# Expert tiles of 384 rows instead of 256, with two PSUM banks for each of two alternating chunks

## The chip, the cores and the metric

The kernel runs on one core of a Trainium2 chip (trn2), in one launch. The metric is the device time of one execution in microseconds, as the median of several runs; less is better. The profile comes from one more execution, recorded by the hardware profiler, whose own time stands beside its span below. All arithmetic is in single precision; where a matmul's operands are marked fp32r, each operand is split into a rounded high part and a low rest, and three products stand for one.

## What is computed

A block of a vision transformer. 64 images of 2 x 104 x 104 are cut into patches (13 x 13 = 169 tokens of width 128 for each image, 10816 tokens in all), pass through an attention block, and then through a mixture of eight experts of which each token takes two:

```
gate_logits = einsum('bsd,de->bse', x, Wg)          # x: layer-normed tokens
topv, topi = top_k(gate_logits, 2); w = softmax(topv)
for e in range(8):
    h = silu(x @ W[e]) * (x @ V[e])                  # 128 -> 512, twice
    y = y + gw[..., e] * (h @ W2[e])                 # 512 -> 128
```

The result is the token plus y.

## The kernel before

The attention part works on pairs of images. For each token it writes two rows into a DRAM buffer `sorted_rows`, one for each chosen expert, at the place that a running count gives: each expert has a section of CAP rows, and the rows of one expert lie one after another. A row is 128 values, the gate weight and the number of the token. When the last pair is done, SyncE writes TT padding rows behind each expert's last row (line 372), VectorE works out a table of NT tiles (lines 944 to 969: first row, expert, and what the scatter-adds have to wait for), and the expert stage runs over these tiles, NT = 21632 // 256 + 8 = 92 of TT = 256 rows. Tiles beyond the last full one take padding rows, which go to rows behind the output.

The expert stage (function `experts`) has one program for each engine, and they are tied by semaphores. For tile t with parity p:

- SyncE loads the tile's rows into `xr` (line 1166).
- TensorE transposes them, two transposes of 128 x 128 into bank 6 + p (`turn`, line 1180). ScalarE rounds the result into the high half of `xT_e` (line 1253), VectorE subtracts to get the low half (line 1284). ScalarE and VectorE likewise copy the high and the low half of the tile expert's weights into `wv` (lines 1247 and 1274).
- TensorE computes four chunks of 128 hidden features (`hidden`, line 1192). A chunk is six matmuls of 256 columns: three for the silu side (m = 0) and three for the other side (m = 1), side by side in one bank. Chunk fc has bank fc for itself, and waits until the product of the same chunk of the tile before has been taken out of it (`h_done` at 4(t-1) + fc + 1).
- ScalarE takes silu of the first half of the bank into `sil` (line 1262), VectorE multiplies it with the second half into `hid` (line 1291, "product fc"). Each product raises `h_done`, each silu raises `silu_done`.
- TensorE computes the down products of 512 to 128 (`down`, line 1204), full single precision, for two groups of 128 rows with four accumulating matmuls each, in bank 4 + p. The profile records each as two, so 16 a tile. The last raises `y_done`.
- VectorE casts the token numbers to indices (`dest`, line 1297), and scales the down result with the gate weight into `yo` (line 1299, two instructions). This raises `y_scaled`.
- GpSimd adds the scaled rows to the output in DRAM by two indirect DMAs (line 1333). Before a tile's adds it waits for earlier adds, for tiles of another expert or of padding for all of the tile before.

The order of the work is written out by hand and is the same in each step. TensorE in step t: chunk 0, chunk 1, turn of tile t + 1, down of tile t - 1 whole, chunk 2, chunk 3. ScalarE: silu 0, silu 1, copy of x and of the weights for t + 1, silu 2, silu 3. VectorE:

```
product(t, p, 0)
product(t, p, 1)
low_x(t + 1, 1 - p)
low_w(t + 1, 1 - p)
scale(t - 1, h - 1 + p, 1 - p)
meta(t + 1, h + p, 1 - p)
product(t, p, 2)
product(t, p, 3)
```

`meta` copies the gate weights and token numbers out of `xr` (line 1280). `scale` waits for `y_done` at t, that is for the down products of tile t - 1. In the attention part, lines 606 to 608 are products of the same kind (three matmuls of high and low parts) with 362 and 512 columns; line 858 subtracts over 384 columns with one operand in PSUM; line 755 multiplies a PSUM operand with a broadcast one; line 1069 is a copy of 384 columns on ScalarE; line 588 is a product ahead of which TensorE waits for VectorE in some pairs.

## Time and profile before

| | us |
|---|---|
| median of 3 runs | 1296.28 (1295.33 to 1297.19) |
| the profiled execution, as timed | 1300.08 |
| its span, first to last instruction | 1298.3 |

| engine | busy us | share of the span |
|---|---|---|
| TensorE matmul | 1152.4 | 89% |
| TensorE weight load | 964.8 | 74% |
| VectorE | 906.0 | 70% |
| ScalarE | 548.0 | 42% |
| GpSimd | 605.5 | 47% |

The granted clock of TensorE is 0.946 of full speed as a mean over the span. The expert stage begins at about 830 us and fills the rest; in the page's forty slices TensorE's digit is 9 (90% or more busy) from there on, but for the last. A busy time counts every instruction from its start to its modelled end, so a matmul's duration overlaps that of its neighbours; the spacing of matmuls has to be read from the starts in the order of time, or from the chain of work that ended last, which gives runs of them without overlap. An idle time in a row is that of the engine just before the instruction, with the event that ended it.

### The profile page before, as it was taken

To read this page: it belongs to the slowest core of one execution; us is meant where nothing else is said; L and a number is where in the kernel's file an instruction comes from. 1 tells how busy PE (TensorE), PEld (TensorE's weight loads), DVE (VectorE), ACT (ScalarE), POOL (GpSimd) and SP (SyncE) were. 2 spreads that over 40 slices of the span, in tenths; PEclk is the share of its full clock that TensorE was granted. 3 is DMA by queue.
4 is the path that set the end of the run, shared out by engine and by line. 5 is a ranking of instruction groups with operands and counts; after the bars stand their busy time and mean duration, and the time that the engine had idled before them with its cause. 6 is when DMAs were issued, how large, how long until landed. Compare 5 with 4: busy or idle time off the path is not lost.

```text
span 1298.3 us, 30866 instructions
## 1 busy us (share of the span) xinstructions
PE 1152.4 (89%) x8352; PEld 964.8 (74%) x8353; DVE 906.0 (70%) x3199; ACT 548.0 (42%) x1301; POOL 605.5 (47%) x655
## 2 busy tenths in 40 slices
PE   4679999997998997999989985499999999999994
PEld 3547666765766665766667663499999999999994
DVE  5527778776678686687787667577777777777773
ACT  1333343432433432433423333355555555555552
POOL 0001443443344442443535435367666666666664
PEclk9689999997999997998999996699999999999998
DMA  8230210201101102102101002343444434444442
GB/s 148 48 132 6 67 31 28 71 31 45 43 30 44 52 27 54 38 25 62 37 18 37 28 27 84 89 53 54 55 53 55 55 51 57 55 53 54 56 53 25
DMA packets 87664, 65.85 MB, mean 51 GB/s; under 512 B 25914, under 2 KB 79994, under 8 KB 87582
## 3 DMA queue, kind: packets, MB, share of 16 engines
q0 software_dynamic: 32704, 24.99, 13.5%
q1 hardware_dynamic: 54878, 39.83, 12.6%
q8 instruction: 44, 0.72, 0.3%
q14 instruction: 38, 0.31, 0.1%
HBM read 33.07 MB, written 31.71 MB: 50 GB/s over the span
## 4 chain that ended last, share of the span: by engine, by line
PE 63%; DVE 13%; issue 10%; POOL 6%; SPq 3%; ACT 2%; DMA 2%; POOLq 0%; DVEq 0%; ACTq 0%
PE bank L1192 20%; PE bank L1204 12%; PE bank L560 5%; PE bank L632 5%; DVE patches L755 5%; PE bank L514 4%; POOL sorted_rows L1102 3%; PE bank L619 2%; PE bank L507 2%; PE bank L625 2%; POOL rstd L1083 2%; PE bank L588 2%; DVE xtok L842 2%; DVE attn L790 2%; PE bank L606 2%
## 5 line engine op out<-in xcount | busy, mean ns | idle before, releaser
L1333 POOL DMA_INDIRECT out_rows<-yo,dest x184 | 302.1, 1642 | 168.0 <-issue 116.9
L1102 POOL DMA_INDIRECT sorted_rows<-xrow_all,sloti x192 | 191.7, 999 | 266.9 <-DVE sloti L930 220.5
L1192 PE MATMUL bank<-xT_e,wv 128*128 128x256 f32 x2208 | 289.7, 287 | 0.9 <-DVE xT_e L1284 0.9
L1192 PEld LDWEIGHTS bank<-xT_e,wv 128*128 128x128 f32 x2208 | 272.6, 190 | 1.3 <-DVE xT_e L1284 1.3
L1291 DVE TENSOR_TENSOR hid<-sil,bank 128x256 f32<-128x256 f32 x368 | 155.1, 422 | 85.2 <-ACT sil L1262 77.2
L1262 ACT ACTIVATE sil<-bank 128x256 f32<-128x256 f32 x368 | 141.6, 385 | 161.3 <-PE bank L1192 158.8
L1204 PE MATMUL bank<-w,hid 128*128 x1472 | 179.5, 275 | 1.0 <-DVE hid L1291 1.0
L1204 PEld LDWEIGHTS bank<-w,hid 128*128 128x128 f32 x1472 | 171.5, 192 | 1.2 <-issue 1.2
L1023 ACT ACTIVATE attn<-bank 128x256 f32<-128x256 f32 x128 | 49.5, 386 | 162.2 <-PE bank L608 162.2
L1247 ACT CAST wv<-wv_all 128x1024 fp32r x92 | 96.3, 1047 | 40.5 <-issue 27.3
L755 DVE TENSOR_TENSOR patches<-bank,gam 128x416 f32<-128x416 f32 (+3 forms) x160 | 103.2, 751 | 12.3 <-PE bank L457 9.3
L514 PE MATMUL bank<-patches,wct 128*128 128x338 f32 x320 | 106.0, 481 | 6.4 <-DVE cbeta L773 6.4
L1081 POOL TENSOR_SCALAR vare<-mv 128x3 f32<-128x3 f32 x64 | 12.4, 194 | 190.7 <-issue 126.3
L514 PEld LDWEIGHTS bank<-patches,wct 128*128 128x128 f32 x320 | 61.9, 201 | 42.6 <-issue 13.7
L1274 DVE CAST wv<-wl_all 128x1024 fp32r x92 | 66.5, 723 | 37.4 <-issue 37.4
L560 PE MATMUL bank<-attn 128*128 128x169 f32 x512 | 84.8, 320 | 5.9 <-DVE attn L790 5.9
L560 PEld LDWEIGHTS bank<-attn 128*128 128x128 f32 x512 | 77.2, 196 | 10.9 <-DVE attn L790 9.3
L632 PE MATMUL bank<-wvo,attn 128*64 128x136 f32 x1024 | 81.2, 301 | 1.5 <-ACT attn L1060 0.7
L1042 ACT ACTIVATE attn<-bank 128x512 f32<-128x512 f32 x96 | 56.6, 598 | 54.7 <-PE bank L608 52.6
L1060 ACT COPY attn<-bank 128x512 f32<-128x512 f32 x32 | 18.8, 587 | 138.3 <-PE bank L625 138.3
L1018 ACT COPY attn<-bank 128x272 f32<-128x272 f32 x128 | 49.9, 390 | 60.8 <-PE bank L632 57.7
L632 PEld LDWEIGHTS bank<-wvo,attn 128*64 128x64 f32 x1024 | 61.2, 144 | 14.7 <-ACT attn L1018 7.1
(182 smaller groups left out, 1950.2 us busy)
## 6 DMA issues: line engine op xcount, KB each, us to landing
xr<-sorted_rows SPq DMA_DIRECT2D x92, 130.0 KB
raw<-in_x SPq DMA_DIRECT2D x64, 84.5 KB
raw<-in_x SPq DMA_DIRECT2D x128, 39.0 KB
out_rows<-attn SPq DMA_DIRECT2D x64, 64.0 KB
sorted_rows<-xrow_all,sloti POOLq DMA_INDIRECT x192, 2.4
out_rows<-yo,dest POOLq DMA_INDIRECT x184
wv_all<-in_L_ffn_W SPq DMA_DIRECT2D x8, 256.0 KB, 5.6
wv_all<-in_L_ffn_V SPq DMA_DIRECT2D x8, 256.0 KB, 5.7
```

The lines of the kernel that those rows point to most:

```text
L514: t = pe.matmul(bank[1][:, 0:PT], wct[:, q], patches[:, par, q, 2 * k:2 * k + 2].rearrange("p b t -> p (b t)"), start=(q == 0), stop=(q == 4))
L560: t = pe.matmul(bank[7][:, TOK * i:TOK * i + TOK], mm[:, pc, i, j, 0:D], qf[:, pc, j, TOK * i:TOK * i + TOK], start=(j == 0), stop=(j == 3))
L632: t = pe.matmul(o_[64 * (h % 2):64 * (h % 2) + 64, col:col + D + HEADS], gT[:, i, NF * h:NF * h + NF], wvo[:, h], start=True, stop=True)
L755: t = ve.tensor_tensor(dst[:, lo:hi], src[:, i0:i0 + hi - lo, :, dy:dy + NP1], gam[:, q, lo:hi].unsqueeze(2).to_broadcast([128, hi - lo, G ...
L1102: po.indirect_dma_start(sorted_rows, bass.IndirectOffsetOnAxis(sloti[:, pd, j, ch:ch + 1], 0), xrow[:, pd, j, ch], None).then_inc(s(f"scat ...
L1192: q = pe.matmul(bank[fc][:, TT * m:TT * m + TT], wv[:, p, w_, m, cols], xT[:, p, x_], start=(w_ + x_ == 0), stop=(w_ == 1))
L1204: q = pe.matmul(bank[4 + p][:, D * a:D * a + D], hid[:, p, fc, 128 * a:128 * a + 128], w2[:, bass.ds(e, 1), fc].rearrange("p e n -> p (e n ...
L1247: ac.copy(wv[:, p, 0].rearrange("p m n -> p (m n)"), wv_all[:, bass.ds(e, 1)].rearrange("p e m n -> p (e m n)")).then_inc(s("w_high"), 1)
L1262: ac.activation(sil[:, fc % 2], bank[fc][:, 0:TT], ACT.Silu).then_inc(s("silu_done"), 1)
L1274: ve.tensor_copy(wv[:, p, 1].rearrange("p m n -> p (m n)"), wl_all[:, bass.ds(e, 1)].rearrange("p e m n -> p (e m n)")).then_inc(s("w_low" ...
L1291: ve.tensor_tensor(hid[:, p, fc], sil[:, fc % 2], bank[fc][:, TT:2 * TT], ALU.mult).then_inc(s("h_done"), 1)
L1333: po.indirect_dma_start(out, bass.IndirectOffsetOnAxis(dest[:, p, a:a + 1], 0), yo[:, p, a], None, compute_op=ALU.add).then_inc(s(f"added{ ...
```

## The change

Tiles have 384 rows, three groups of 128 (NA = 3), so there are 21632 // 384 + 8 = 64 of them. A chunk's two sides are matmuls of 384 columns, each in a bank of its own: chunks 0 and 2 use banks 0 and 1, chunks 1 and 3 banks 2 and 3. A chunk therefore waits for the product two chunks earlier (`h_done` at 4t + fc - 1). The down products are issued in three pieces of four matmuls, one for each group of 128 rows: behind chunk 0, behind chunk 2 and behind chunk 3 of the next tile's step, and the last raises `y_done`. The scaling is one instruction over all three groups, with the gate weights broadcast. The scatter-adds are three a tile, and the padding rows 384 for each expert. `hid` and `yo` lie in columns of `attn` that the attention part no longer uses. The order of ScalarE's and VectorE's steps is as before.

```diff
--- before.py
+++ after.py
@@ -37,7 +37,8 @@
 QW = 2 * HEAD + 64 + TAIL + 1
 NTRASH = 4 * 128
 NSTAT = 5 * C * S * S
-TT = 256
+TT = 384
+NA = TT // 128
 CAP = NTOK + TT
 TILES_E = -(-NTOK // TT)
 NT = (2 * NTOK) // TT + E
@@ -46,7 +47,7 @@
 
 
 _SEGS = dict(ident=128, sel44=R1, sel0=R1, wab=2, e127=HEADS * HEADS, iota8=8, iotacap=8,
-             dup=2 * NCH, junk=4 * NCH, tri=128, ones=128, tok=NCH, mhalf=4, padrow=2 * RW, tile=NT, lag=NT, steps=TILES_E, incl=E * E,
+             dup=2 * NCH, junk=4 * NCH, tri=128, ones=128, tok=NCH, mhalf=4, padrow=NA * RW, tile=NT, lag=NT, steps=TILES_E, incl=E * E,
              selr=2 * (HEADS // 2) * 128)
 SEG, _o = {}, 0
 for _k, _n in _SEGS.items():
@@ -88,10 +89,10 @@
     seg("ones")[:] = 1
     seg("tok")[:] = np.stack([p, TOK + p, HEAD + p // 64 * TOK + p % 64], 1)
     seg("mhalf")[:] = -0.5
-    for a in range(2):
+    for a in range(NA):
         seg("padrow")[:, a * RW + RW - 1] = NTOK + a * 128 + p
     seg("tile")[:] = np.arange(NT)
-    seg("lag")[:] = 16 + 32 * ((np.arange(NT) + 1) // 2)
+    seg("lag")[:] = 16 + 16 * NA * ((np.arange(NT) + 1) // 2)
     seg("steps")[:] = np.arange(TILES_E) * TT
     seg("incl")[:] = np.tril(np.ones((E, E))).reshape(-1)
     return c
@@ -270,7 +271,7 @@
 
         met = (s("small_in"), 16 * 11)
         expert_sync, expert_tensor, lo_high, expert_scalar, lo_low, expert_vector, expert_gpsimd = experts(
-            nc, ctx, s, met, ffw2, out, K, ident, table, wv_all, sorted_rows, bank)
+            nc, ctx, s, met, ffw2, out, K, ident, table, wv_all, sorted_rows, bank, attn[:, 8 * PT:])
 
         block = ctx.enter_context(nc.Block())
 
@@ -342,8 +343,8 @@
             load_group(0)
 
             sp.wait_ge(s("small_in"), 16 * NSMALL)
-            pad = K("padrow").rearrange("p (a n) -> p a n", a=2)
-            sp.dma_start(sorted_rows[E * CAP:E * CAP + TT].rearrange("(a p) n -> p a n", a=2), pad).then_inc(s("pads_out"), 16)
+            pad = K("padrow").rearrange("p (a n) -> p a n", a=NA)
+            sp.dma_start(sorted_rows[E * CAP:E * CAP + TT].rearrange("(a p) n -> p a n", a=NA), pad).then_inc(s("pads_out"), 16)
 
             def step(n, k, g, par, a, b, c, d, fr):
                 if fr and k == 0:
@@ -369,7 +370,7 @@
             sp.wait_ge(s("ends_ready"), 1)
             for e in range(E):
                 r = sp.value_load(ends[0:1, e:e + 1], min_val=e * CAP, max_val=e * CAP + NTOK)
-                sp.dma_start(sorted_rows[bass.ds(r, TT)].rearrange("(a p) n -> p a n", a=2), pad).then_inc(s("pads_out"), 16)
+                sp.dma_start(sorted_rows[bass.ds(r, TT)].rearrange("(a p) n -> p a n", a=NA), pad).then_inc(s("pads_out"), 16)
             for q in range(2):
                 sp.wait_ge(s(f"h2_out{q}"), NPAIR // 2 * 64)
             sp.wait_ge(s("pads_out"), 16 * (1 + E))
@@ -962,7 +963,7 @@
             ve.tensor_scalar(table[:, :, 1], owner[:], float(E - 1), None, ALU.min).then_inc(s("table_ready"), 1)
 
 
-            chain(ve.tensor_scalar(full[:], owner[:], float(E), 32.0, ALU.is_lt, ALU.mult))
+            chain(ve.tensor_scalar(full[:], owner[:], float(E), 16.0 * NA, ALU.is_lt, ALU.mult))
             chain(ve.tensor_tensor(alike[:, 1:], owner[:, 1:], owner[:, 0:NT - 1], ALU.is_equal))
             chain(ve.tensor_tensor(inner[:, 1:], alike[:, 1:], full[:, 1:], ALU.mult))
             ve.tensor_copy(table[:, 0:1, 2], K("lag")[0:1, 0:1])
@@ -1125,20 +1126,21 @@
 
 
 
-def experts(nc, ctx, s, met, ffw2, out, K, ident, table, wv_all, sorted_rows, bank):
+def experts(nc, ctx, s, met, ffw2, out, K, ident, table, wv_all, sorted_rows, bank, dead):
     def sb(name, shape, dt=F32):
         return ctx.enter_context(nc.sbuf_tensor(name, shape, dt))
 
     wv = sb("wv", [128, 2, 2, 2, F], F32R)
     wl_all = sb("wl_all", [128, E, 2, F])
     w2 = sb("w2", [128, E, 4, D])
-    xr = sb("xr", [128, 2, 2, RW])
-    meta_ = sb("meta_", [128, 2, 2, 2])
-    dest = sb("dest", [128, 2, 2], U32)
+    xr = sb("xr", [128, 2, NA, RW])
+    meta_ = sb("meta_", [128, 2, NA, 2])
+    dest = sb("dest", [128, 2, NA], U32)
     xT = sb("xT_e", [128, 2, 2, TT], F32R)
     sil = sb("sil", [128, 2, TT])
-    hid = sb("hid", [128, 2, 4, TT])
-    yo = sb("yo", [128, 2, 2, D])
+
+    hid = dead[:, 0:8 * TT].rearrange("p (s c n) -> p s c n", s=2, c=4)
+    yo = dead[:, 8 * TT:10 * TT].rearrange("p (s a n) -> p s a n", s=2, a=NA)
 
     def steps(step):
         def run(eng):
@@ -1163,7 +1165,7 @@
             r = sp.value_load(table[0:1, bass.ds(t, 1), 0], min_val=0, max_val=E * CAP)
             at_least(sp, s("tok_t"), t - 1)
             at_least(sp, s("meta_done"), t - 1)
-            sp.dma_start(xr[:, p], sorted_rows[bass.ds(r, TT)].rearrange("(p a) n -> p a n", a=2)
+            sp.dma_start(xr[:, p], sorted_rows[bass.ds(r, TT)].rearrange("(p a) n -> p a n", a=NA)
                          ).then_inc(s(f"rows_in{p}"), 16)
 
         rows(0, 0, 0)
@@ -1176,7 +1178,7 @@
         def turn(t, h, p):
             pe.wait_ge(s(f"rows_in{p}"), 16 * (h + 1))
             at_least(pe, s("xT_low_e"), t - 1)
-            for a in range(2):
+            for a in range(NA):
                 q = pe.transpose(bank[6 + p][:, 128 * a:128 * a + 128], xr[:, p, a, 0:D], ident)
             q.then_inc(s("tok_t"), 1)
 
@@ -1185,40 +1187,47 @@
                 pe.wait_ge(s("xT_low_e"), t + 1)
                 pe.wait_ge(s("w_low"), t + 1)
                 pe.wait_ge(s("w_high"), t + 1)
-            at_least(pe, s("h_done"), 4 * (t - 1) + fc + 1)
+            at_least(pe, s("h_done"), 4 * t + fc - 1)
             cols = slice(128 * fc, 128 * fc + 128)
             for m in range(2):
                 for w_, x_ in ((0, 0), (0, 1), (1, 0)):
-                    q = pe.matmul(bank[fc][:, TT * m:TT * m + TT],
+                    q = pe.matmul(bank[2 * (fc % 2) + m][:, 0:TT],
                                   wv[:, p, w_, m, cols], xT[:, p, x_],
                                   start=(w_ + x_ == 0), stop=(w_ == 1))
             q.then_inc(s("hv_done"), 1)
 
-        def down(t, p, e):
-            pe.wait_ge(s("h_done"), 4 * t + 4)
-            if isinstance(t, int) and t == 0:
-                pe.wait_ge(s("w2_in"), 16 * E)
-            at_least(pe, s("y_scaled"), t - 1)
-            for a in range(2):
-                for fc in range(4):
-                    q = pe.matmul(bank[4 + p][:, D * a:D * a + D], hid[:, p, fc, 128 * a:128 * a + 128],
-                                  w2[:, bass.ds(e, 1), fc].rearrange("p e n -> p (e n)"), start=(fc == 0), stop=(fc == 3))
-            q.then_inc(s("y_done"), 1)
+        def down(t, p, a, e):
+            if a == 0:
+                pe.wait_ge(s("h_done"), 4 * t + 4)
+                if isinstance(t, int) and t == 0:
+                    pe.wait_ge(s("w2_in"), 16 * E)
+                at_least(pe, s("y_scaled"), t - 1)
+            for fc in range(4):
+                q = pe.matmul(bank[4 + p][:, D * a:D * a + D], hid[:, p, fc, 128 * a:128 * a + 128],
+                              w2[:, bass.ds(e, 1), fc].rearrange("p e n -> p (e n)"), start=(fc == 0), stop=(fc == 3))
+            if a == NA - 1:
+                q.then_inc(s("y_done"), 1)
 
         def step(t, h, p, more, prev):
+            e = expert_of(pe, t - 1) if prev else None
             hidden(t, p, 0)
+            if prev:
+                down(t - 1, 1 - p, 0, e)
             hidden(t, p, 1)
             if more:
                 turn(t + 1, h + p, 1 - p)
+            hidden(t, p, 2)
             if prev:
-                down(t - 1, 1 - p, expert_of(pe, t - 1))
-            hidden(t, p, 2)
+                down(t - 1, 1 - p, 1, e)
             hidden(t, p, 3)
+            if prev:
+                down(t - 1, 1 - p, 2, e)
 
         pe.wait_ge(s("table_ready"), 2)
         turn(0, 0, 0)
         steps(step)(pe)
-        down(NT - 1, 1, expert_of(pe, NT - 1))
+        for a in range(NA):
+            down(NT - 1, 1, a, expert_of(pe, NT - 1))
 
 
     PLACES_LOW = {(0, 1): (0, 2), (0, 2): (2, 4), (1, 0): (4, 6), (1, 1): (6, 8), (1, 2): (8, 10),
@@ -1259,7 +1268,7 @@
                     high_w(t + 1, 1 - p)
                 ac.wait_ge(s("hv_done"), 4 * t + fc + 1)
                 at_least(ac, s("h_done"), 4 * t + fc - 1)
-                ac.activation(sil[:, fc % 2], bank[fc][:, 0:TT], ACT.Silu).then_inc(s("silu_done"), 1)
+                ac.activation(sil[:, fc % 2], bank[2 * (fc % 2)][:, 0:TT], ACT.Silu).then_inc(s("silu_done"), 1)
 
         ac.wait_ge(s("table_ready"), 2)
         ac.wait_ge(s("lo_split"), 2 * E)
@@ -1288,16 +1297,15 @@
             ve.wait_ge(s("silu_done"), 4 * t + fc + 1)
             if fc == 0:
                 at_least(ve, s("y_done"), t - 1)
-            ve.tensor_tensor(hid[:, p, fc], sil[:, fc % 2], bank[fc][:, TT:2 * TT], ALU.mult).then_inc(s("h_done"), 1)
+            ve.tensor_tensor(hid[:, p, fc], sil[:, fc % 2], bank[2 * (fc % 2) + 1][:, 0:TT], ALU.mult).then_inc(s("h_done"), 1)
 
         def scale(t, h, p):
             ve.wait_ge(s("y_done"), t + 1)
             ve.wait_ge(s("meta_done"), t + 1)
-            ve.wait_ge(s(f"added{p}"), 32 * h + 16)
+            ve.wait_ge(s(f"added{p}"), 16 * NA * h + 16)
             ve.tensor_copy(dest[:, p], meta_[:, p, :, 1])
-            for a in range(2):
-                q = ve.tensor_scalar(yo[:, p, a], bank[4 + p][:, D * a:D * a + D], meta_[:, p, a, 0:1], None, ALU.mult)
-            q.then_inc(s("y_scaled"), 1)
+            ve.tensor_tensor(yo[:, p], bank[4 + p][:, 0:TT].rearrange("p (a n) -> p a n", a=NA),
+                             meta_[:, p, :, 0:1].to_broadcast([128, NA, D]), ALU.mult).then_inc(s("y_scaled"), 1)
 
         def step(t, h, p, more, prev):
             product(t, p, 0)
@@ -1325,18 +1333,18 @@
 
 
             if not (isinstance(t, int) and t == 0):
-                others = po.value_load(table[0:1, bass.ds(t, 1), 2], min_val=16, max_val=16 + 32 * NT)
-                wait_alone(po, met, (s("y_scaled"), t + 1), (s(f"added{p}"), 32 * h + 16), (s(f"added{1 - p}"), others))
+                others = po.value_load(table[0:1, bass.ds(t, 1), 2], min_val=16, max_val=16 + 16 * NA * NT)
+                wait_alone(po, met, (s("y_scaled"), t + 1), (s(f"added{p}"), 16 * NA * h + 16), (s(f"added{1 - p}"), others))
             else:
-                wait_alone(po, met, (s("y_scaled"), t + 1), (s(f"added{p}"), 32 * h + 16))
-            for a in range(2):
+                wait_alone(po, met, (s("y_scaled"), t + 1), (s(f"added{p}"), 16 * NA * h + 16))
+            for a in range(NA):
                 po.indirect_dma_start(out, bass.IndirectOffsetOnAxis(dest[:, p, a:a + 1], 0), yo[:, p, a], None,
                                       compute_op=ALU.add).then_inc(s(f"added{p}"), 16)
 
 
-        pad = K("padrow").rearrange("p (a n) -> p a n", a=2)
-        for p in range(2):
-            po.dma_start(out[NTOK + 128 * p:NTOK + 128 * p + 128], pad[:, p, 0:D]).then_inc(s(f"added{p}"), 16)
+        pad = K("padrow").rearrange("p (a n) -> p a n", a=NA)
+        po.dma_start(out[NTOK:NTOK + 128], pad[:, 0, 0:D]).then_inc(s("added0"), 16)
+        po.dma_start(out[NTOK + 128:NTOK + TT].rearrange("(a p) n -> p a n", a=NA - 1), pad[:, 1:, 0:D]).then_inc(s("added1"), 16)
         po.wait_ge(s("table_ready"), 3)
         add(0, 0, 0)
         add(1, 0, 1)
@@ -1344,7 +1352,7 @@
             add(2 * i, i, 0)
             add(2 * i + 1, i, 1)
         for p in range(2):
-            po.wait_ge(s(f"added{p}"), 16 * NT + 16)
+            po.wait_ge(s(f"added{p}"), 8 * NA * NT + 16)
 
     return sync, tensor, lo_high, scalar, lo_low, vector, gpsimd
```

## Rows read from the trace of the kernel before

**Rows 1.** granted clock and busy time of stretches: us, busy by engine, PEclk, DMA share, GB/s

```profile
840.00:1264.00 424.00, 424.00 (x3653) 424.00 (x3652) 302.95 (x869) 247.81 (x522) 285.94 (x174) 1.00 0.41 54
```

**Rows 2.** the chain of work that ended last, one tile: start, us, what

```profile
1032.95 1.79 PE bank L1204 x16
1034.73 2.87 PE bank L1192 x24
1037.60 0.22 PE bank L1180 x2
1037.82 1.79 PE bank L1204 x16
```

**Rows 3.** the same chain, at the start of the expert stage

```profile
822.37 2.65 DMA sorted_rows<-cst
...
830.07 2.93 PE bank L1192 x12
```

**Rows 4.** order of time, last tile: start, us, engine, line, operation, idle before it

```profile
1280.32 0.42 DVE L1291 TENSOR_TENSOR hid<-sil,bank 128x256 f32<-128x256 f32 x1 [0.30 <-ACT sil L1262]
...
1280.88 2.05 PE L1204 MATMUL bank<-w,hid 128*128 x16 [1.02 <-DVE hid L1291]
1282.96 0.17 DVE L1297 CAST dest<-meta_ 128x2 uint32<-128x2 f32 x1 [2.23 <-PE bank L1204]
1283.04 0.60 DVE L1299 TENSOR_SCALAR yo<-bank,meta_ 128x128 f32<-128x128 f32 x2
...
1290.91 1.55 POOL L1333 DMA_INDIRECT out_rows<-yo,dest  x1 [0.31 <-issue]
```

**Rows 5.** order of time, TensorE in the attention part

```profile
411.43 0.33 PE L607 MATMUL bank<-xT,wqp 128*128 128x362 f32 x1
...
412.10 0.33 PE L608 MATMUL bank<-xT,wqp 128*128 128x362 f32 x1
...
418.56 0.39 PE L607 MATMUL bank<-wkp,xT 128*128 128x512 f32 x1
...
419.49 0.40 PE L608 MATMUL bank<-wkp,xT 128*128 128x512 f32 x1
```

**Rows 6.** groups by line and shape, attention part: busy us, mean ns | idle before

```profile
L755 DVE TENSOR_TENSOR patches<-bank,gam 128x416 f32<-128x416 f32 x60 | 48.5, 888 | 3.5 <-PE bank L457 1.9
...
L858 DVE TENSOR_TENSOR xT<-bank,xT 128x384 fp32r<-128x384 f32 x21 | 11.6, 552 | 0.4
...
L1069 ACT COPY attn<-bank 128x384 f32<-128x384 f32 x22 | 10.7, 484 | 0.0
```

**Rows 7.** order of time, VectorE and GpSimd in one expert tile

```profile
1000.94 0.60 DVE L1299 TENSOR_SCALAR yo<-bank,meta_ 128x128 f32<-128x128 f32 x2
...
1001.65 0.17 DVE L1280 COPY meta_<-xr 128x4 f32<-128x4 f32 x1
1001.76 0.42 DVE L1291 TENSOR_TENSOR hid<-sil,bank 128x256 f32<-128x256 f32 x1
...
1002.30 1.56 POOL L1333 DMA_INDIRECT out_rows<-yo,dest  x1 [1.25 <-issue]
```

**Rows 8.** costliest groups of the page: busy us, mean ns of one | idle before, releaser

```profile
L1333 POOL DMA_INDIRECT out_rows<-yo,dest x184 | 302.1, 1642 | 168.0 <-issue 116.9
```

**Rows 9.** order of time, TensorE's wait ahead of line 588, twice

```profile
590.94 1.73 PE L588 MATMUL bank<-ident_gate,h1T 128*128 128x136 f32 x6 [1.67 <-DVE h1T L867]
...
680.41 0.96 PE L588 MATMUL bank<-ident_gate,h1T 128*128 128x136 f32 x6 [1.67 <-DVE h1T L867]
```

**Rows 10.** granted clock and busy time of ten microseconds from each wait on

```profile
590.00:600.00 10.00, 9.06 (x64) 7.03 (x65) 7.60 (x29) 2.94 (x9) 5.21 (x7) 0.66 0.18 52
...
680.00:690.00 10.00, 8.65 (x72) 6.31 (x73) 9.31 (x31) 2.79 (x9) 6.42 (x8) 1.00 0.15 49
```

## The prediction

> **What bounds the kernel now.** I read the table of granted clock and span first, then the chain of work that ended last, then the order of time of one expert tile, and last the groups of instructions by line. Times are microseconds unless marked. In the expert stage TensorE never stops: over a stretch of 424 it is busy for all 424 at full clock, 2.4 GHz [rows 1]. The chain of what ended last stays on TensorE from tile to tile: 16 down matmuls (1.79), 24 hidden matmuls (2.87), and two transposes (0.22). One tile is 1037.82 - 1032.95 = 4.87 [rows 2]. From the first hidden matmul (830.07) to the end of the last down product (1280.88 + 1.79 = 1282.67) are 452.6 [rows 3, 4]: 92 tiles at 4.87 are 448.0, and 4.6 are the cold start and the wait in the last tile. So a change here is worth what it does to TensorE's work per tile and to TensorE's waits, of which there are none now.
>
> **The work of TensorE.** 64 tiles of 384 rows are 24576 rows, 92 of 256 were 23552, so the computed rows grow by 4.3%. A gain can only come from what a matmul costs beyond its columns. A hidden matmul of 256 columns takes 2.87 / 24 = 0.120 from start to start [rows 2]. The same kind of product in the attention part takes, at 362 columns, (412.10 - 411.43) / 4 = 0.1675, and at 512 columns (419.49 - 418.56) / 4 = 0.2325, at full clock too [rows 5]. On the line between these two, 384 columns are 0.1675 + 22 x 0.000433 = 0.177. Bounds: 384 / 2.4 GHz = 0.160 for the columns alone, and 0.180 for 1.5 times the present 0.120. I take 0.177, because 362 is the nearest width. The down matmuls keep their shape, 1.79 / 16 = 0.112, and become 24 records a tile; three transposes take 0.33. A tile is 24 x 0.177 + 24 x 0.112 + 0.33 = 4.25 + 2.69 + 0.33 = 7.27, and 64 of them are 465.3, against 448.0: **+17.3** before any wait. The larger tile is not cheaper in TensorE's work.
>
> **The wait that the change adds.** The diff moves the down products of the previous tile from one block after hidden chunk 1 to three pieces, behind chunks 0, 2 and 3. VectorE's order is not changed: products 0 and 1, low half of x, low half of the weights, scale of the previous tile, meta, products 2 and 3. VectorE runs in order. The scale waits for `y_done`, which now comes from the third piece, TensorE's last work of the step. Behind the scale on VectorE are queued meta and products 2 and 3. And chunk 0 of the next tile now waits for product 2 (`h_done` 4t - 1), because its two banks are those of chunk 2; before, each chunk had a bank of its own and waited for a product one whole tile old. So a loop closes once a tile: third down piece, scale, meta, product 2, next chunk 0. Nothing is queued on TensorE that could fill it, since the chunk's wait stands ahead of everything else.
>
> The length of the wait, term by term, from the end of the third piece. To the start of the cast of the indices: 1282.96 - 1282.67 = 0.29 [rows 4]. Cast to scale: 0.08 [rows 4]. The scale is now one tensor_tensor over 384 columns out of PSUM; the nearest row, a subtraction of 384 columns with one operand in PSUM, takes 0.552 [rows 6]. Scale to meta: 1001.65 - (1000.94 + 0.60) = 0.11; meta to product: 0.11 [rows 7]. Product 2 at 384 columns: 0.55 by the same row [rows 6]. End of a product to TensorE's start: 1280.88 - (1280.32 + 0.42) = 0.14 [rows 4]. Sum 0.29 + 0.08 + 0.55 + 0.11 + 0.11 + 0.55 + 0.14 = **1.83 a tile**. The scale's second operand is broadcast, which no row of that shape shows. The upper bound is the multiplication with a broadcast operand, 888 ns for 416 columns [rows 6], or 0.82 for 384: the wait is 2.1, and 2.2 with a slow first weight load. The lower bound is 1.6, if scale, meta and product overlap at the 0.08 of cast and scale. I take 1.83, because the first row has the same width and plain runs, and the new operand has runs of 128. It occurs ahead of tiles 2 to 63, 62 times: 62 x 1.83 = **+113.5**. The last down block waits for both products as well, about 1 more than the present last tile: **+1**.
>
> **What stays hidden.** Two banks for each chunk also make chunk 2 wait for product 0 and chunk 3 for product 1. Counted from the start of chunk 0: chunk 0 is done at 1.06, its product at 1.06 + 0.29 + 0.48 (activation, by ScalarE's 384-column copy [rows 6]) + 0.55 + 0.14 = 2.5, and chunk 2 starts at 1.06 + 0.90 + 1.06 + 0.33 = 3.35. Product 1 is ready at 3.02 + 1.46 = 4.5, and chunk 3 starts at 5.3. Both have 0.8 of cover, which the down pieces give; without them each would cost some 0.1 to 0.4. ScalarE's copy of x and cast of the weights end near 5.5, VectorE's low halves near 6.2, and the scale cannot start before 7.6: VectorE will idle about 1.4 ahead of it. GpSimd issues three scatter-adds a tile, 3 x 1.64 with gaps 0.3, 0.3 and 1.25 [rows 4, 7, 8], so 6.8 of a tile of 9.1: free. The loads of rows (195 KB instead of 130) have over a tile of time. The moves of `hid` and `yo` into dead columns and the merged scale cost nothing beyond the above. If the wait were gone, GpSimd at 6.8 against 7.27 would be next.
>
> **Start and end.** Before the expert stage the eight pad writes grow by half. The last of them landed 2.65 after its issue, on the chain [rows 3]; issues 0.4 each, by half longer, and the landing by half longer are 8 x 0.2 + 1.3 = 2.9, with 0 and 4 as bounds (issues or landings may not stretch). I take +2. The routing table gets smaller, but VectorE's chain ends ahead of SyncE's, so that hides. At the end, 1298.3 - 1282.67 = 15.6 are now spent after the last down product, since padding tiles' adds wait for one another. After it: 0.92 to the scaled rows, 0.76 to the first add [rows 7], three adds 5.3, then as now 1298.3 - (1290.91 + 1.55) = 5.8 [rows 4], together 12.8: **-2.8**.
>
> **Sum.** Against the profiled execution's span of 1298.3: + 17.3 + 113.5 + 1 + 2 - 2.8 = +131.0, a span of 1429.3. The median of the runs before, 1296.28, is 2.0 below that span, so the forecast is 1427.3, say **1427**.
>
> **Rivals.** *The clock falls in the new waits.* TensorE stood for 1.67 ahead of line 588 in the attention part. After one such wait the granted clock over the next 10 was 0.66, after another of the same length it stayed 1.00 [rows 9, 10]. A mean of 0.66 over 10 is 3.4 of work lost. Mine are 1.8 long, but dense matmuls stand on both sides, where there transposes and small products stood; so probably not. If each wait cost 1.7, half of that row's loss, it would be 62 x 1.7 = +105, 1532; in every third tile, 1462. By the Trainium skill, TensorE: Matmul & The Clock Gate, A second HAM failure mode, short idles between groups that cycle through PSUM banks make the clock swing; that is this case's shape. *The wait does not bite*, because the scale would find `y_done` already set: 1427 - 114.5 = 1312. For it speaks only that VectorE has 1.4 to spare per tile; against it the order of both engines. *Faster:* TensorE gapless, and a wide matmul costs its columns alone, 0.160. Then a tile is 6.86, 26 less over 64 tiles than 7.27, so 1286. It decides at 448.0 / 64 = 7.0 a tile, so below 0.166 a matmul and with no wait at all; the 362 columns already take 0.1675.
>
> **Chances.** Wait of 1.6 to 2.2 at full clock 0.78, centre 1427, its own range 1397 to 1452. Clock falls 0.13. No wait 0.05. Faster 0.03. Other 0.01. The lower end comes from a wait of 1.6 (-14) and matmuls at 0.167 (-15): 1397. The upper end takes a wait of 2.2 (+23), two more at the start, and the clock's fall in every third tile: 1468. About 0.2% can be told from no change. Faster 0.03, same 0.01, slower 0.96.
>
> **What would show it.** The period of a tile near 9.1, with 24 hidden matmuls near 4.25 of it; TensorE idle ahead of the hidden matmuls, released by VectorE's `hid`, 62 times at about 1.7 in the records; VectorE idle ahead of the cast to `dest`, released by the down product, 1.4 each; granted clock 1.00. A TensorE without gaps and a tile near 7.3 would prove the loop wrong; a tile over 10 with a clock under 1.00 would prove the first rival; a hidden matmul far from 0.177 the price of the width.

## The result and the profile after

The changed kernel takes 1429.26 us (median of 8 runs, 1428.74 to 1430.66), against 1297.70 for the kernel before measured beside it. The ratio is 1.1016, with a 95% interval of 1.1004 to 1.1028. The forecast was 1427. The span of the profiled execution is 1426.6.

Two of the costliest groups on the page of the changed kernel (busy us, mean ns of one, idle before it and the releaser):

```profile
L1341 POOL DMA_INDIRECT out_rows<-attn,dest x192 | 299.1, 1558 | 302.0 <-issue 235.4
L1194 PE MATMUL bank<-xT_e,wv 128*128 128x384 f32 x1536 | 333.2, 353 | 100.7 <-DVE attn L1300 99.6
```

Against [rows 8], GpSimd issues slightly more adds (192 instead of 184) and is idle ahead of them for much longer. TensorE now waits 99.6 for VectorE ahead of the hidden matmuls, where it had not waited. The table of waits names both halves of it (engine and line, what it waited for, us in total, times, longest):

```profile
DVE dest L1306 <- PE bank L1206: 121.0, 64, 3.9
...
PE bank L1194 <- DVE attn L1300: 99.6, 63, 1.7
```

VectorE waits for the third down piece, 64 times, and TensorE waits for VectorE's product, 63 times. Neither is short of capacity; each waits for the other in turn. The granted clock of a long stretch (us, busy by engine PE, PEld, DVE, ACT, POOL; then clock, DMA share, GB/s) answers to [rows 1]:

```profile
845.00:1390.00 545.00, 448.07 (x3063) 434.64 (x3064) 243.65 (x544) 197.06 (x360) 281.12 (x181) 1.00 0.33 44
```

TensorE is busy for 82% of it, at full clock. One tile in the chain of work that ended last, with `attn` L1307 the scale and `attn` L1300 the product (both now lie in columns of `attn`), against [rows 2]:

```profile
999.99 1.31 PE bank L1194 x6
1001.30 0.89 PE bank L1206 x8
1002.19 1.05 PE bank L1194 x6
1003.24 0.33 PE bank L1182 x3
1003.56 1.05 PE bank L1194 x6
1004.61 0.89 PE bank L1206 x8
1005.50 1.05 PE bank L1194 x6
1006.55 0.91 PE bank L1206 x8
...
1007.59 0.11 DVE dest L1306
1007.70 0.53 DVE attn L1307
...
1008.32 0.07 DVE meta_ L1289
...
1008.43 0.57 DVE attn L1300
...
1009.04 1.32 PE bank L1194 x6
```

The loop stands there as it was forecast: third down piece, cast, scale, meta, product 2, chunk 0 of the next tile. A tile is 1009.04 - 999.99 = 9.05. TensorE stands from 1006.55 + 0.91 = 1007.46 to 1009.04, that is for 1.58. The chain counts 1.31 for the first chunk after the wait and 1.05 for the others. The order of time of the same tile, which gives starts and whole durations, shows that this chunk's matmuls are hardly slower:

```profile
999.99 1.31 PE L1194 MATMUL bank<-xT_e,wv 128*128 128x384 f32 x6 [1.60 <-DVE attn L1300]
...
1001.14 1.05 PE L1206 MATMUL bank<-w,attn 128*128 x8
...
1001.95 1.29 PE L1194 MATMUL bank<-xT_e,wv 128*128 128x384 f32 x6
...
1003.07 0.49 PE L1182 MATMUL bank<-cst,xr 128*128 128x128 f32 x3
```

Chunk 0 lasts 1.31 and chunk 1 lasts 1.29, and the next group starts 1.15 and 1.12 after their starts. In a stream the groups overlap at their ends, and the chain counts each only from the end of the one before; after a gap there is nothing to overlap with. A wait therefore costs more than TensorE stands: 9.05 - 7.19, the tile of the first run below, is 1.86, of which 1.58 is standing and 0.27 lost overlap. Since ends of matmuls are modelled, the sum is surer than its division.

### The profile page after: what moved, and what is told of

It reads as the page before. It is cut to its first block, busy times and chain, and to the rows that moved or that the text cites. A ratio compares the mean times of both kernels' runs of the same rounds, so it can differ in the third digit from the quotient of the medians.

```text
span 1426.6 us, 27316 instructions
## 1 busy us (share of the span) xinstructions
PE 1177.8 (83%) x7752; PEld 976.8 (68%) x7753; DVE 842.5 (59%) x2855; ACT 496.2 (35%) x1133; POOL 602.3 (42%) x663
## 3 DMA queue, kind: packets, MB, share of 16 engines
q0 software_dynamic: 33872, 25.58, 12.8%
## 4 chain that ended last, share of the span: by engine, by line
PE 59%; DVE 17%; issue 10%; POOL 6%; SPq 4%; ACT 2%; DMA 1%; DVEq 0%; POOLq 0%; ACTq 0%
PE bank L1194 20%; PE bank L1206 12%; PE bank L561 4%; DVE patches L756 4%; PE bank L633 4%; PE bank L515 4%; POOL sorted_rows L1103 3%; DVE attn L1300 2%; DVE attn L1307 2%; PE bank L620 2%; SPq L333 2%; PE bank L589 2%; PE bank L626 2%; POOL rstd L1084 2%; PE bank L508 2%
## 5 line engine op out<-in xcount | busy, mean ns | idle before, releaser
L1341 POOL DMA_INDIRECT out_rows<-attn,dest x192 | 299.1, 1558 | 302.0 <-issue 235.4
L1194 PE MATMUL bank<-xT_e,wv 128*128 128x384 f32 x1536 | 333.2, 353 | 100.7 <-DVE attn L1300 99.6
L1194 PEld LDWEIGHTS bank<-xT_e,wv 128*128 128x128 f32 x1536 | 257.1, 190 | 113.3 <-DVE attn L1300 107.1
L1271 ACT ACTIVATE sil<-bank 128x384 f32<-128x384 f32 x256 | 125.5, 490 | 350.5 <-PE bank L1194 350.4
L1300 DVE TENSOR_TENSOR attn<-sil,bank 128x384 f32<-128x384 f32 x256 | 136.3, 553 | 183.6 <-ACT sil L1271 183.6
L1206 PE MATMUL bank<-w,attn 128*128 x1536 | 202.7, 275 | 2.0 <-DVE attn L1300 1.7
L1206 PEld LDWEIGHTS bank<-w,attn 128*128 128x128 f32 x1536 | 198.6, 191 | 2.5 <-issue 2.5
L561 PEld LDWEIGHTS bank<-attn 128*128 128x128 f32 x512 | 75.9, 193 | 10.9 <-DVE attn L791 9.3
L1306 DVE CAST dest<-meta_ 128x3 uint32<-128x3 f32 x64 | 10.9, 170 | 121.0 <-PE bank L1206 121.0
L1256 ACT CAST wv<-wv_all 128x1024 fp32r x64 | 67.0, 1047 | 27.4 <-issue 14.9
L620 PE MATMUL bank<-attn,xtok 128*128 128x512 f32 x128 | 68.9, 620 | 0.0
```

The source lines that it names most:

```text
L561: t = pe.matmul(bank[7][:, TOK * i:TOK * i + TOK], mm[:, pc, i, j, 0:D], qf[:, pc, j, TOK * i:TOK * i + TOK], start=(j == 0), stop=(j == 3))
L620: pe.matmul(bank[(6, 1)[i]][:, :], xtok[:, p, i], kf[:, i], start=True, stop=False)
L1194: q = pe.matmul(bank[2 * (fc % 2) + m][:, 0:TT], wv[:, p, w_, m, cols], xT[:, p, x_], start=(w_ + x_ == 0), stop=(w_ == 1))
L1206: q = pe.matmul(bank[4 + p][:, D * a:D * a + D], hid[:, p, fc, 128 * a:128 * a + 128], w2[:, bass.ds(e, 1), fc].rearrange("p e n -> p (e n ...
L1256: ac.copy(wv[:, p, 0].rearrange("p m n -> p (m n)"), wv_all[:, bass.ds(e, 1)].rearrange("p e m n -> p (e m n)")).then_inc(s("w_high"), 1)
L1271: ac.activation(sil[:, fc % 2], bank[2 * (fc % 2)][:, 0:TT], ACT.Silu).then_inc(s("silu_done"), 1)
```

## The experiments

The theory is that loop. Its rivals: the wider matmuls and the pieces between them cost TensorE more work; the shared banks cost a wait whatever VectorE does; the late down piece costs whatever the banks are.

**The scale last.** VectorE's step, reordered:

```diff
+            product(t, p, 2)
+            product(t, p, 3)
             if prev:
                 scale(t - 1, h - 1 + p, 1 - p)
             if more:
                 meta(t + 1, h + p, 1 - p)
-            product(t, p, 2)
-            product(t, p, 3)
```

> VectorE does products 2 and 3 before it scales the previous tile; nothing else is changed. Theory (a loop from the third down piece over the scale and product 2 to the next chunk 0): the 62 waits of 1.84 go, 1429.3 - 62 x 1.84 = 1315, TensorE without gaps, a tile 7.22. Rival (the time comes from the wider matmuls and the down pieces between them, as work): stays at 1429. Rival (two banks for each chunk cost a wait whatever VectorE's order is): between 1315 and 1429, with a wait ahead of chunks 2 and 3.

Measured: 1318.2, ratio to before 1.0166 (1.0137 to 1.0194). The stretch of its expert stage, then its chain:

```profile
845.00:1270.00 425.00, 425.00 (x3014) 423.01 (x3014) 241.82 (x532) 193.80 (x354) 281.72 (x177) 1.00 0.40 55
```

```profile
1000.80 0.89 PE bank L1206 x8
1001.69 1.05 PE bank L1194 x6
1002.74 0.89 PE bank L1206 x8
1003.63 1.05 PE bank L1194 x6
1004.68 0.89 PE bank L1206 x8
1005.57 1.05 PE bank L1194 x6
1006.62 0.33 PE bank L1182 x3
1006.95 1.05 PE bank L1194 x6
1007.99 0.89 PE bank L1206 x8
```

TensorE has no gap, and a tile is 1007.99 - 1000.80 = 7.19. The order of VectorE's step was worth 1429.3 - 1318.2 = 111, or 1.79 for each of 62 tiles; a tile itself got shorter by 1.86, and the later end, below, takes back the difference. The rest, 1318.2 - 1296.7 = 21.5, remains with the wait gone. TensorE's work is 12.1 of it (64 x 7.19 - 92 x 4.87), and the longer start 2.4 (830.65 - 810.81 = 19.8 in this run, against 17.4 before, as worked out below). Most of what is left lies at the end:

```profile
1291.48 3.60 PE L1206 MATMUL bank<-w,attn 128*128 x24 [0.37 <-DVE attn L1300]
...
1295.72 0.17 DVE L1306 CAST dest<-meta_ 128x3 uint32<-128x3 f32 x1 [3.84 <-DMA out_rows<-attn,dest]
```

The last down product ends at 1295.08, and the span at 1315.9, 20.8 later; before it was 1298.3 - (1280.88 + 2.05) = 15.4 [rows 4]. GpSimd is late with the adds of the last tiles, which wait for one another, so that even VectorE's last cast waits for an add to land. That is 5.4, and the three terms make 19.9 of the 21.5. The run also shows that two banks for each chunk cost no wait at this size, where a down piece stands between chunks 0 and 1, between chunks 2 and 3, and behind chunk 3.

**The third piece one chunk earlier.** VectorE's order stays; the pieces stand behind chunks 0, 1 and 2:

```diff
             hidden(t, p, 1)
+            if prev:
+                down(t - 1, 1 - p, 1, e)
             if more:
                 turn(t + 1, h + p, 1 - p)
             hidden(t, p, 2)
             if prev:
-                down(t - 1, 1 - p, 1, e)
+                down(t - 1, 1 - p, 2, e)
             hidden(t, p, 3)
-            if prev:
-                down(t - 1, 1 - p, 2, e)
```

> The down pieces stand behind chunks 0, 1 and 2, so the last is done one chunk (1.05) earlier; VectorE's order as in the changed kernel. Theory: the wait shrinks by that chunk, from 1.84 to 0.79 a tile, 1429.3 - 62 x 1.05 = 1364. Rival (work of TensorE, not a wait): 1429, since the same matmuls are issued.

Measured: 1364.8, ratio 1.0517 (1.0491 to 1.0542). The wait shrank by the chunk that now lies beside VectorE's work: (1429.3 - 1364.8) / 62 = 1.04. TensorE's instructions are the same, in another order, so this is no work of TensorE.

**The scale twice, in three places.** The same instruction once more, into columns that nobody reads:

```diff
+            ve.tensor_tensor(spare[:, p], bank[4 + p][:, 0:TT].rearrange("p (a n) -> p a n", a=NA),
+                             meta_[:, p, :, 0:1].to_broadcast([128, NA, D]), ALU.mult)
             ve.tensor_tensor(yo[:, p], bank[4 + p][:, 0:TT].rearrange("p (a n) -> p a n", a=NA),
                              meta_[:, p, :, 0:1].to_broadcast([128, NA, D]), ALU.mult).then_inc(s("y_scaled"), 1)
```

With the scale last:

> The scaling twice as well, but with products 2 and 3 ahead of it, as in the run with the scale last. Theory: outside the loop the same extra instruction costs nothing, so the time of that run, 1315, within 0.2%. Rival (VectorE's amount of work counts): 30 more than that run.

Measured: 1317.3, ratio 1.0161 (1.0135 to 1.0187), against 1318.2 with it once. Outside the loop 64 more instructions of 0.55 cost nothing.

In the changed kernel:

> The scaling instruction of 384 columns is issued twice, first into columns that nobody reads. Theory: it lies in the loop, so each tile is longer by one more instruction back to back, 0.47: 1429.3 + 63 x 0.47 = 1459. Rival (VectorE is off the path, idle for 121 in all ahead of its cast): 1429.

Measured: 1504.1, ratio 1.1595 (1.157 to 1.1619). That is in the loop, but 75 more and not 29. The stretch of the expert stage, and the first chunk of three tiles in the chain (here `hidden` is line 1195):

```profile
850.00:1450.00 600.00, 480.49 (x2987) 467.39 (x2987) 262.61 (x583) 192.78 (x352) 272.92 (x176) 0.92 0.28 39
```

```profile
1002.67 1.31 PE bank L1195 x6
...
1012.20 2.29 PE bank L1195 x6
...
1023.31 1.31 PE bank L1195 x6
```

The clock is 0.92, so it fell from 2.4 to 1.2 GHz for parts of the stretch. The tile from 1002.67 to 1012.20 took 9.53, which is 9.05 and the forecast 0.48. The next took 11.11, and its chunk 0 took 2.29 at the low clock: one fall costs 1.58. The 1504.1 - (1429.3 + 30) = 45 that were not expected are then 28 such falls among 62 tiles. In the chain 29 of 61 tiles take 11.0 to 11.1 and the others 9.5, which agrees.

In the order with the early piece, to keep the wait short:

> The down pieces behind chunks 0, 1 and 2, and the scaling twice. Without the second scaling this order took 1364.8, with a wait of about 0.8 a tile. Theory (the extra instruction lies in the loop, and what the same addition cost beyond 0.47 a tile in the changed order was the fall of the clock after waits of over 2): the wait is now about 1.3, too short for the clock to fall, so 1364.8 + 62 x 0.5 = 1395, granted clock 1.00 throughout the expert stage. Rival (the extra instruction itself costs 1.2 a tile, by its own work): 1364.8 + 75 = 1440.

Measured: 1391.2, ratio 1.0729 (1.071 to 1.0749):

```profile
850.00:1330.00 480.00, 422.33 (x2887) 404.14 (x2886) 257.75 (x568) 191.22 (x341) 264.06 (x170) 1.00 0.34 47
```

At full clock the second scale costs (1391.2 - 1364.8) / 62 = 0.43 a tile. The rest in the run before came from the clock, not from the instruction.

**How near the clock was to falling.** One more scaling over a third of the columns, in the changed kernel:

```diff
+            ve.tensor_tensor(spare[:, p, 0:1], bank[4 + p][:, 0:D].rearrange("p (a n) -> p a n", a=1),
+                             meta_[:, p, 0:1, 0:1].to_broadcast([128, 1, D]), ALU.mult)
```

> The changed kernel with one more scaling instruction over only 128 of the 384 columns, into columns that nobody reads. Theory: the wait grows by about 0.26 to 2.1 a tile, 1429.3 + 62 x 0.26 = 1445 with the clock at 1.00; if the clock already falls at this length, each fall costs another 1.6, so up to 1490, and the granted clock is under 1.00. Rival (VectorE off the path): 1429.

Measured: 1490.6, ratio 1.1488 (1.1463 to 1.1514). The stretch, then its chain at one gap, and the chunk behind the next gap:

```profile
850.00:1450.00 600.00, 492.30 (x3050) 478.82 (x3049) 253.66 (x600) 196.55 (x359) 279.34 (x180) 0.92 0.29 39
```

```profile
1002.75 0.91 PE bank L1207 x8
...
1005.44 1.82 PE bank L1195 x6
...
1016.29 1.32 PE bank L1195 x6
```

TensorE stood from 1003.66 to 1005.44, 1.78. After that gap the clock was low, after the next of the same kind not. An instruction that lengthens a gap by 0.20 thus made the kernel 61 slower, 12 by itself (62 x 0.20) and 49 by the clock. In the chain 30 of 61 tiles take 10.8 to 10.9, and the others 9.2 to 9.3.

**Which part closes the loop, at 256 rows.** Four arrangements of the changed kernel with TT = 256, two pieces instead of three. First the order of the change:

```diff
-TT = 384
+TT = 256
...
             hidden(t, p, 2)
-            if prev:
-                down(t - 1, 1 - p, 1, e)
             hidden(t, p, 3)
             if prev:
-                down(t - 1, 1 - p, 2, e)
+                down(t - 1, 1 - p, 1, e)
```

> The changed kernel at 256 rows a tile (92 tiles; two banks for each of two alternating chunks, down pieces behind chunk 0 and behind chunk 3, one scaling instruction). Theory: the loop is in the order, not in the size, so each tile waits: 0.3 + 0.08 + 0.4 + 0.1 + 0.1 + 0.4 + 0.1 = 1.5 ahead of chunk 0, and 0.3 ahead of chunk 3, which has no down piece as cover; 4.87 + 1.8 = 6.7 a tile, 1297.7 + 90 x 1.8 = 1460. Rival (the loss comes from the wider matmuls): 1298.

Measured, in a single execution: 1463.2, which is 165.5 above the kernel before, where the other kernels here spread over less than 10. The loss is there in full without a single wider matmul, so the width was not its cause.

Then, with that order, a bank of its own for each chunk (ScalarE and VectorE read from the same bank; their two lines are left out here):

```diff
-            at_least(pe, s("h_done"), 4 * t + fc - 1)
+            at_least(pe, s("h_done"), 4 * (t - 1) + fc + 1)
...
-                    q = pe.matmul(bank[2 * (fc % 2) + m][:, 0:TT],
+                    q = pe.matmul(bank[fc][:, TT * m:TT * m + TT],
```

> As the run at 256 rows with the changed order, but each chunk again has a bank of its own and waits for the product one tile older. Theory (only the late down piece and the shared banks together close the loop): product 2 is no longer ahead of chunk 0, chunk 2 starts 1.66 after the end of the down piece and product 2 is done at about 1.5, so 1298 to 1305. Rival (the late down piece alone costs): 1460, as with the shared banks.

Measured: 1410.6, ratio 1.0875 (1.0852 to 1.0897). Neither expectation holds. The order of time shows what I had left out:

```profile
1004.06 0.97 PE L1194 MATMUL bank<-xT_e,wv 128*128 128x256 f32 x6
...
1004.98 1.29 DVE L1298 TENSOR_TENSOR attn<-sil,bank 128x256 f32<-128x256 f32 x3
...
1005.87 1.15 PE L1206 MATMUL bank<-w,attn 128*128 x8 [0.84 <-DVE attn L1298]
```

Chunk 0 starts at once (1004.06), as own banks let it. But the first down piece stands right behind it and needs all four products of its tile, and product 3 stands behind the scale on VectorE too. The loop closes through the input of the down piece when it does not close through the banks. So I put the whole down block at the end of the step, with own banks:

```diff
             hidden(t, p, 0)
-            if prev:
-                down(t - 1, 1 - p, 0, e)
             hidden(t, p, 1)
...
             hidden(t, p, 3)
             if prev:
+                down(t - 1, 1 - p, 0, e)
                 down(t - 1, 1 - p, 1, e)
```

> 256 rows, a bank of its own for each chunk, and the whole down block of the previous tile at the end of the step. VectorE scales ahead of products 2 and 3 as always. In the run with own banks and a first down piece behind chunk 0 TensorE waited 1.0 a tile ahead of that piece, for product 3. Theory (what costs is that something early in the next step needs product 2 or 3: chunk 0 by shared banks, or the first down piece by its input): here nothing early does, chunk 2 starts 1.66 after the block and product 2 is done at about 1.3, so 1298 to 1303. Rival (a `y_done` at the end of the step is enough to cost): 1400 or more.

Measured: 1298.9, ratio 1.0011 (0.9994 to 1.0029), no difference from the kernel before:

```profile
850.00:1270.00 420.00, 420.00 (x3615) 420.00 (x3614) 275.13 (x775) 226.54 (x518) 267.39 (x172) 1.00 0.39 54
```

A late down block and a scale ahead of products 2 and 3 cost nothing by themselves, if nothing early in the next step needs those products.

The other half: shared banks, with the whole down block behind the turn, ahead of chunk 2, as in the kernel before.

> 256 rows, two banks for each of two alternating chunks, and the whole down block behind chunk 1, as in the kernel before. Theory: the scale is no longer late, but nothing stands between chunk 2, chunk 3 and the next chunk 0, which waits for product 2, and that comes behind ScalarE's cast of the weights: 0.5 a tile, 1297.7 + 90 x 0.5 = 1343. Rival (shared banks cost nothing where the scale is early): 1298.

Measured: 1337.9, ratio 1.0308 (1.0289 to 1.0327). Its chain from chunk 2 on:

```profile
1004.83 0.73 PE bank L1194 x6
...
1005.58 0.39 ACT sil L1268
...
1006.00 0.43 DVE attn L1297
...
1006.47 1.58 PE bank L1194 x11
```

Shared banks have a wait of their own. The chain goes from chunk 2 over its silu and product to chunk 0, with chunk 3 as the only cover; it costs (1337.9 - 1296.6) / 91 = 0.45 a tile. In the changed kernel, where down pieces stand between the chunks, TensorE had no such wait ahead of chunks 2 and 3, and with the scale last none ahead of chunk 0. That it is the pieces that hide it fits both, but no run at 384 rows took them away.

Last, the shared banks and the pieces with the scale last, the same step of VectorE as in the first experiment:

> 256 rows with the changed order and banks, but the scale behind product 3. Theory: no wait for the scale; chunk 3 still waits 0.3 for product 1, and chunk 0 up to 0.5 for product 2, held up by ScalarE's cast: 4.87 + 0.3 to 0.8 a tile, 1325 to 1370. It would beat the kernel before only if both were hidden: 1298.

Measured: 1347.6, ratio 1.0381 (1.036 to 1.0401), within what was expected. Here TensorE stands for at most 0.03 at a time in the chain, but twice in each tile, at chunks 0 and 3, the chunk counts 0.98 and not 0.71, because the stream was broken and its overlap lost: a tile takes 5.43 against 4.87. At 256 rows this arrangement does not beat the kernel before. No version here did.

## Why the prediction was right, and where it was not

**Work of TensorE.** Forecast 7.27 a tile and 0.177 a hidden matmul, from 362 and 512 columns in the attention part. The gapless tile measured 7.19 and a chunk 1.05, 0.175 a matmul, so the work grew by 12.1 and not by 17.3. The reading that the larger tile is not cheaper held: without the wait the kernel is still 1.7% slower than before.

**Length of the wait.** Forecast 1.83; the tile measured 1.86 more than the gapless one, 1.58 of standing and 0.27 of lost overlap. The sum held, but one of its terms held something that it did not name. The prediction let the last down block before end at 1280.88 + 1.79, with the 1.79 that such a block counts in a stream. [rows 4] give it 2.05 from start to end, so from there to the cast are 0.03 and not 0.29, and the terms add up to 1.57, which is the standing alone. The 0.26 too much in that term is in size the overlap that a gap loses. The prediction gave this no term, so that its sum came so close was in part luck. Next to that, two small terms were off and met: end of the third piece to the cast is 0.13 (1007.46 to 1007.59) for 0.03, and product to TensorE 0.04 for 0.14. The slow first weight load that the upper bound allowed for did not show (1.31 against 1.29 for a chunk). The scale with its broadcast operand took 0.55, as the plain subtraction of 384 columns did, not the 0.82 that the row with a broadcast multiplication gives.

**Number of waits, cover and clock.** The 62 waits were there. TensorE did not wait ahead of chunks 2 and 3, as worked out. GpSimd, which I had named as next behind TensorE, shows as such in the run with the scale last, but only at its end. VectorE idled 121.0 / 64 = 1.89 ahead of the cast, not 1.4: the low halves ended at 1005.8, earlier than I had them, which changes nothing, since they end ahead of the down piece. The clock stayed at 1.00. Its chance of 0.13 was too small for how near it was: 0.20 more of gap and it fell in nearly half of the tiles. By the Trainium skill, TensorE: Matmul & The Clock Gate, A second HAM failure mode, frequent short idles between groups of matmuls that cycle through PSUM banks make the clock swing. The traces here agree at 1.78 of standing a tile (clock 0.92) and do not at 1.58 (clock 1.00).

**Start.** From the last pad counts to the first hidden matmul I had allowed +2. The end of VectorE's cast to `ends` is the point that both kernels pass. Before, in the order of time:

```profile
812.65 0.16 DVE L945 CAST ends<-endf 1x8 int32<-1x8 f32 x1
```

After, in the order of time and then in the chain:

```profile
809.57 0.16 DVE L946 CAST ends<-endf 1x8 int32<-1x8 f32 x1
```

```profile
819.20 4.82 DMA sorted_rows<-cst
...
825.26 2.47 DMA xr<-sorted_rows
...
829.90 4.10 PE bank L1194 x12
```

To the first hidden matmul are 829.90 - 809.57 = 20.3, against 830.07 - 812.65 = 17.4 before [rows 3], so +2.9: the last pad write landed after 4.82 instead of 2.65, and the row load, third transpose and wider copies of the first tile, which I had not counted, added 0.8. The issues of the eight pad writes, for which I had allowed 1.6 more, did not stretch (8.83 from the first to the last, against 8.91 before). In these two executions the attention part, which the change leaves alone, happened to end 3.1 earlier after, and hid it.

**End.** This step failed: the forecast took 2.8 off for a last tile whose adds start at once. The order of time of the end (GpSimd and VectorE's last scale):

```profile
1410.68 1.55 POOL L1341 DMA_INDIRECT out_rows<-attn,dest  x1 [0.30 <-issue]
...
1411.09 0.55 DVE L1307 TENSOR_TENSOR attn<-bank,meta_ 128x384 f32<-128x384 f32 x1
...
1414.71 1.55 POOL L1341 DMA_INDIRECT out_rows<-attn,dest  x1 [2.48 <-DMA out_rows<-attn,dest]
```

The scaled rows are ready at 1411.64, but GpSimd starts at 1414.71. The last step is a short one, the adds of the tile before are issued until 1412.23, and a tile of padding waits until they have landed. The last down products start at 1407.27 and take 3.70, so they end at 1410.97, and 1426.6 - 1410.97 = 15.6 are spent after them, as many as the prediction had read for the kernel before, and not 12.8.

The sum: from the first hidden matmul to the end of the last down product the forecast was 452.6 + 131.8 = 584.4, and 1410.97 - 829.90 = 581.1 were measured, 3.3 less. The first hidden matmul came 2.2 earlier than forecast (829.90 against 832.07), for the reason above, and the end took 2.8 longer. So the span is 2.7 below the forecast one: errors of both signs met here too. The median came out 2.0 above the unrounded forecast of 1427.3, because the prediction put it 2.0 below the span, as before, where it lies 2.7 above.

## What to carry to other kernels

When a step's work on one engine is moved later, go through the other engines' orders and list what stands behind the instruction that waits for it; then ask which of that the first engine needs early in its next round. Three things had to meet for this loop: a late last piece, a scale ahead of two products, and something early that needs them. At 384 rows undoing the second gave the wait back, and moving the first by a chunk gave back that chunk; at 256 rows undoing the third gave all of it back. Shared banks had at 256 rows a smaller wait of their own, even with the scale last. And a wait that looks like nothing in the chain can still cost the overlap of the stream, here 0.27 each time. Before making a tile wider, read the price of a width from products of the nearest width in the same trace, and count the rows that padding adds.

## What was not expected of the hardware

In this kernel TensorE's clock had a sharp edge. With 1.58 of standing in each tile of 9.05 it was granted 1.00 over 545 us; with 1.78 in each tile it was 0.92 over 600, and a fall cost 1.6 each time, in about half of the tiles. The waits of 1.67 in the attention part, with other work around them, lie between: the clock fell after one and not after the other [rows 9, 10]. A small instruction on VectorE, which lengthened each gap by 0.2, therefore cost 61 us in all. A still longer gap, of 2.04, with the whole scale twice, did not make it fall more often (29 of 61 tiles, against 30).
